# Eight store buffers in the expanding stages, and the layer 3 path product over 128 rows, in a four-layer graph network kernel

## The chip, the cores and the metric

The kernel runs on one core of one Trainium2 chip. The metric is the device time of one execution in microseconds (us), the median over runs. Busy times, waits and clocks come from one profiled execution.

## What is computed

The graph has 12500 nodes of 128 features and 212500 directed edges. Four layers each normalise the nodes, form a message per edge, add the messages up per node and add the result to the nodes. The change touches layers 2 and 3 (counted from 0):

```python
def _L2_gnn_ref(x, src_idx, dst_idx):
    x_j = x[src_idx]
    agg = jax.ops.segment_sum(x_j, dst_idx, num_segments=x.shape[0])
    return x + agg

def _L3_gnn_ref(x, sh, coeff, src, dst, ki, kj, ko):
    xg = x[src]                                   # [edges, 128]
    vals = coeff[None, :] * xg[:, ki] * sh[:, kj]  # [edges, 64]; sh is [edges, 16]
    msg = jnp.zeros((sh.shape[0], D_OUT), dtype=x.dtype).at[:, ko].add(vals)
    return jnp.zeros((x.shape[0], D_OUT), dtype=x.dtype).at[dst].add(msg)

h = jnp.maximum(_layernorm(x, axis=-1), 0.0)
x = x + _L2_gnn_ref(h, src, dst)
h = jnp.maximum(_layernorm(x, axis=-1), 0.0)
x = x + _L3_gnn_ref(h, edge_attr_16, ...)
```

## The kernel before

The nodes lie in SBUF as 98 windows of 128. The edges are sorted by source window and destination window and packed into chunks of four (K = G = 4); 128 chunks make a group, so a group is 512 edge places. There are 568 groups (N). Each stage is one block in which every engine runs its own loop over the groups, in steps of eight (`in_step`, DEEP = 8), and the engines meet only at semaphores. A pair such as `(3, path)` in a call of `in_step` says that an engine does this piece for the group three ahead. Matrix products are in float32, and TensorE carries out each one as two instructions, each with its own load of the stationary operand.

Layers 2 and 3 have two edge stages each.

**The expanding stage** (`expand_by_src`, lines 1746 to 1842) copies each edge's source row out to DRAM. For a group, VectorE turns the 512 place numbers (`f_places`, loaded four groups at a time) into a one-hot matrix `f_onehot_t` (`spread_out`, L1777, four groups ahead). TensorE multiplies it with the window's rows (`own`, L1801, four products, eight instructions) into one of four PSUM slots (`f_own_ps`). VectorE copies the first half of the slot (`take`, L1785) and ScalarE the second (L1816) into the buffer `f_out`, and SyncE stores the buffer (`store`, L1835) to `h_by_src` (layer 2, 256 KB a group) or `g_by_src` (layer 3, 128 KB). There are four buffers (SLOTS = 4). Both copies wait on the semaphore `stored` until the store from the same buffer, four groups earlier, has landed. VectorE works in order, so while its copy waits, its next one-hot matrix waits too. The loads of the places are issued on SyncE's queue as well, ahead of the store of every fourth group.

**The summing stage** (`sums_by_dst`, lines 1847 to 1989) fetches the rows in destination order and adds them up. In layer 3 it has one more product. For a group:

- GpSimd gathers the 128 KB of rows from `g_by_src` into `other` (printed as node_table, L1897), eight deep.
- SyncE loads the group's edge attributes `d_sh_t`, 64 rows (4 edges of a chunk x 16 attributes) x 128 chunks, eight deep (L1886).
- TensorE multiplies `d_sh_t` (stationary) with the constant `pick_sh` (64 rows x 256 columns) into `d_path_ps` (`path`, L1964, two instructions over 64 rows).
- VectorE multiplies that with the gathered rows to `d_value` (`weigh`, L1925) and makes a one-hot matrix of the destinations (L1914), which ScalarE widens to float32 (L1951).
- TensorE adds up with `d_value` stationary and the one-hot matrix moving (`sum_up`, L1975, eight instructions over 128 rows), and VectorE adds the result to `segment_sums` (L1159).

TensorE's order in a step is `sum_up` of group q+1, then `path` of group q+3. VectorE's order is add of group q, index of q+8, `weigh` of q+2, one-hot of q+3. The product's constant `pick_sh` is built once at the start of the program in `load_constants` (L378): column n of copy j has coeff[n] in row 16 j + kj[n] and zeros elsewhere.

After the layer 3 sums `update_nodes` maps the 64 summed paths to 128 features by a product over 64 rows (`u_out`, L1086).

Of the kernel before, what the change touches and what calls it, by code (L numbers as in the profile page):

```python
# [15 lines left out]
F32 = mybir.dt.float32  # L16
# [3 lines left out]
I32 = mybir.dt.int32  # L20
I16 = mybir.dt.int16
ALU = mybir.AluOpType
ACT = mybir.ActivationFunctionType
AX = mybir.AxisListType

P = 128
F = 128
K = 4
G = K
SLOTS = 4  # L30
DEEP = 8
BODY = G * DEEP
BANK = 512
NRBF, NEF, NSH, NPATH = 20, 32, 16, 64
# [14 lines left out]
NR, NS = NRBF + 1, NSH  # L49
# [33 lines left out]
def allocate(nc, ctx, m):  # L83
    def sb(name, shape, dt=F32):
        return ctx.enter_context(nc.sbuf_tensor(name, shape, dt))
# [58 lines left out]
    m.w2 = sb("w2", [F, F])  # L144
    m.b2 = sb("b2", [P, F])
    m.pick_in = sb("pick_in", [F, F])
    m.pick_sh = sb("pick_sh", [K * NS, K, NPATH])
    m.pick_out = sb("pick_out", [NPATH, F])

    def dram(name, shape, dt=F32):  # L150
# [14 lines left out]
def group_of(table, q, width):  # L165

    return table.rearrange("(g p) c -> p g c", p=P)[:, bass.ds(q, 1), 0:width].rearrange("p g c -> p (g c)")
# [99 lines left out]
def load_constants(nc, m, w):  # L267

    with ExitStack() as ctx:
# [3 lines left out]
        loaded, made, cast, dve = sem("c_loaded"), sem("c_made"), sem("c_cast"), sem("c_dve")  # L273
        iota_i = ctx.enter_context(nc.sbuf_tensor("iota_i", [P, P], I32))
        ki = ctx.enter_context(nc.sbuf_tensor("ki", [F, NPATH], I32))
        kj = ctx.enter_context(nc.sbuf_tensor("kj", [K * NS, NPATH], I32))
        ko = ctx.enter_context(nc.sbuf_tensor("ko", [NPATH, 1], I32))
        ki_f = ctx.enter_context(nc.sbuf_tensor("ki_f", [F, NPATH], F32))
        kj_f = ctx.enter_context(nc.sbuf_tensor("kj_f", [K * NS, NPATH], F32))
        ko_f = ctx.enter_context(nc.sbuf_tensor("ko_f", [NPATH, 1], F32))  # L280
        iota_f = ctx.enter_context(nc.sbuf_tensor("iota_f", [P, P], F32))
        place = ctx.enter_context(nc.sbuf_tensor("place", [P, 1], F32))
        sh_place = ctx.enter_context(nc.sbuf_tensor("sh_place", [P, K], F32))
        coeff = ctx.enter_context(nc.sbuf_tensor("coeff", [K * NS, NPATH], F32))
        b_f2 = ctx.enter_context(nc.sbuf_tensor("b_f2", [P, F], F32))
        rest = [ctx.enter_context(nc.sbuf_tensor(f"b_f2_rest{n}", [P, F], F32)) for n in range(2)]
        part = [ctx.enter_context(nc.sbuf_tensor(f"b_f2_part{n}", [P, F], BF16)) for n in range(3)]
# [3 lines left out]
        def rows(v, n):  # L291
            return v.rearrange("(a n) -> a n", a=1).to_broadcast([n, v.shape[0]])
# [6 lines left out]
            (m.w1_ba[:, 0:F], w["w1"][F:2 * F, :]), (m.w1_ba[:, F:2 * F], w["w1"][0:F, :]),  # L299
            (m.b1[:, :], rows(w["b1"], P)),  # L300
            (m.w2[:, :], w["w2"]), (m.b2[:, :], rows(w["b2"], P)),
            (ki[:, :], rows(w["ki"], F)), (kj[:, :], rows(w["kj"], K * NS)),
            (ko[:, :], w["ko"].rearrange("(n a) -> n a", a=1)), (coeff[:, :], rows(w["coeff"], K * NS)),
        ]
        transfers = 16 * len(loads)

# [24 lines left out]
        def _(v):  # L331
# [43 lines left out]
            v.wait_ge(dve, 3)  # L375
            v.tensor_scalar(m.pick_in[:, 0:NPATH], ki_f[:, :], place[:, 0:1], None, ALU.is_equal)
            for j in range(K):
                v.scalar_tensor_tensor(m.pick_sh[:, j, :], kj_f[:, :], sh_place[0:K * NS, j:j + 1], coeff[:, :],  # L378
                                       ALU.is_equal, ALU.mult)
            v.tensor_scalar(m.pick_out[:, :], iota_f[0:NPATH, :], ko_f[:, 0:1], None, ALU.is_equal)  # L380

# [1366 lines left out]
def expand_by_src(nc, m, layer, table, to, columns):  # L1748

    W, N = m.windows, m.groups  # L1750
    with ExitStack() as ctx:
        def sb(name, shape, dt=F32):
            return ctx.enter_context(nc.sbuf_tensor(name, shape, dt))

        places = sb(f"f_places_{layer}", [P, DEEP, G * P], U8)
        oh_t = sb(f"f_onehot_t_{layer}", [P, SLOTS, G * P])
        out = sb(f"f_out_{layer}", [P, SLOTS, G, columns])
        own_ps = [[ctx.enter_context(nc.psum_tensor(f"f_own_ps{b}{h}_{layer}", [P, BANK], F32))[:, 0:2 * F]
                   .rearrange("p (g f) -> p g f", g=2) for h in range(2)] for b in range(SLOTS)]
        stored = m.row_in  # L1760
        stored.use(SLOTS, 1)
        placed = m.placed
        placed.use(DEEP, 1)
        spread = Steps(nc, ctx, f"f_spread_{layer}", before=7)
# [5 lines left out]
        @block.vector  # L1770
        def _(v):
            def spread_out(q, k):
                quad = k - k % SLOTS

                v.wait_ge(placed.sems[quad], placed.after(q - k % SLOTS, quad))
                v.wait_ge(owned.sem, owned.before_reuse(q, SLOTS))
                v.tensor_scalar(oh_t[:, k % SLOTS, :], places[:, k, :], m.place1[:, 0:1], None, ALU.is_equal  # L1777
                                ).then_inc(spread.sem, 1)

            def take(q, k):  # L1780
                s = k % SLOTS

                v.wait_ge(stored.sems[s], stored.before(q, s))
                v.wait_ge(owned.sem, owned.after(q))
                v.tensor_copy(out[:, s, 0:2, :], own_ps[s][0][:, :, 0:columns]).then_inc(taken.sem, 1)  # L1785

            taken.start(v)
            spread.start(v)
            in_step(v, N, DEEP, (0, take), (4, spread_out))
# [19 lines left out]
        @block.scalar  # L1809
        def _(act):  # L1810
            def take(q, k):
                s = k % SLOTS

                act.wait_ge(stored.sems[s], stored.before(q, s))
                act.wait_ge(owned.sem, owned.after(q))
                act.activation(out[:, s, 2:4, :], own_ps[s][1][:, :, 0:columns], ACT.Copy).then_inc(taken_too.sem, 1)  # L1816

            taken_too.start(act)
            in_step(act, N, DEEP, (0, take))

        @block.sync
        def _(sp):
            def load_places(q, k):

                if k % SLOTS == 0:
                    wait_apart(m, sp, spread.sem, spread.before_reuse(q + SLOTS - 1, DEEP))
                    sp.dma_start(places[:, k:k + SLOTS, :].rearrange("p s e -> p (s e)"), places_of(m.sloc_rows, q, SLOTS)
                                 ).then_inc(placed.sems[k], 16)

            def store(q, k):  # L1830
                s = k % SLOTS

                wait_apart(m, sp, taken.sem, taken.after(q))
                wait_apart(m, sp, taken_too.sem, taken_too.after(q))
                sp.dma_start(group_of(to, q, G * columns), out[:, s, :, :].rearrange("p g f -> p (g f)")  # L1835
                             ).then_inc(stored.sems[s], 16)

            in_step(sp, N, DEEP, (DEEP, load_places), (0, store))
            for q in range(N - SLOTS, N):
                sp.wait_ge(stored.sems[q % SLOTS], stored.after(q, q % SLOTS))  # L1840
        stored.again(N)
        placed.again(N, SLOTS)

# [1 line left out]
def sums_by_dst(nc, m, layer, source, columns, weighted):  # L1845

    W, N = m.windows, m.groups
    with ExitStack() as ctx:
        def sb(name, shape, dt=F32):
            return ctx.enter_context(nc.sbuf_tensor(name, shape, dt))  # L1850
# [9 lines left out]
        sum_ps = [bank(f"d_sum_ps{b}_{layer}") for b in range(SLOTS)]  # L1860
        path_ps = [bank(f"d_path_ps{b}_{layer}") for b in range(2)]
        value = sb(f"d_value_{layer}", [P, 2, G + F // columns - 1, columns])
        sh_t = sb(f"d_sh_t_{layer}", [K * NS, DEEP, P])
        row_in = m.row_in
        row_in.use(DEEP, 1)
        came = m.moved
# [13 lines left out]
        if weighted:  # L1880
            @block.sync
            def _(sp):
                def load(q, k):

                    wait_apart(m, sp, pathed.sem, pathed.before_reuse(q, DEEP))
                    sp.dma_start(sh_t[:, k, :], m.sh_t.rearrange("(g c) e -> c g e", c=K * NS)[:, bass.ds(q, 1), :]  # L1886
                                 .rearrange("c g e -> c (g e)")).then_inc(row_in.sems[k], 16)

                in_step(sp, N, DEEP, (0, load))
# [14 lines left out]
        def _(v):  # L1904
# [31 lines left out]

            added.start(v)
            if weighted:
                v.memset(value[:, :, G:, :], 0.0).then_inc(padded, 1)
                valued.start(v)  # L1940
                in_step(v, N, DEEP, (0, add_summed), (DEEP, make_index), (2, weigh), (3, make_onehot))
            else:
                in_step(v, N, DEEP, (0, add_summed), (DEEP, make_index), (3, make_onehot))
# [169 lines left out]
```

## Time and profile before

| | |
|---|---|
| median of 3 runs | 10731.4 us (10729.41 to 10734.33) |
| the profiled execution's own time | 10773.28 us |
| its span, first to last instruction | 10771.5 us |
| mean granted TensorE clock | 0.897 |
| busy in the span: PE, PEld, DVE, ACT, POOL | 90%, 78%, 66%, 43%, 38% |
| layer 2 expanding stage | 6863 to 7503 us |
| layer 2 summing stage | 7511 to about 8158 us |
| layer 3 expanding stage | 8360 to 8906 us |
| layer 3 summing stage | 8912 to 10703 us |

PE is TensorE's products, PEld its loads of the stationary operand, which overlap PE; DVE is VectorE, ACT ScalarE, POOL GpSimd, SP SyncE. A granted clock of 1.00 is 2.4 GHz, 0.50 is 1.2 GHz. Busy times of PE include the pipelined tail of each product, so a busy PE is not one at its peak; what a product costs is read from the distance of starts. DMA share is the mean busy share of the core's 16 DMA engines. The time of the profiled execution lies 41.9 us above the median of the runs.

### The profile page before, as it was taken

To read this page: it belongs to the slowest core of one execution; us is meant where nothing else is said; L and a number is where in the kernel's file an instruction comes from. 1 tells how busy PE (TensorE), PEld (TensorE's weight loads), DVE (VectorE), ACT (ScalarE), POOL (GpSimd) and SP (SyncE) were. 2 spreads that over 40 slices of the span, in tenths; PEclk is the share of its full clock that TensorE was granted. 3 is DMA by queue.
4 is the path that set the end of the run, shared out by engine and by line. 5 is a ranking of instruction groups with operands and counts; after the bars stand their busy time and mean duration, and the time that the engine had idled before them with its cause. 6 is when DMAs were issued, how large, how long until landed. Compare 5 with 4: busy or idle time off the path is not lost. (4 is left out here: it accounts for less than half of the span.)

```text
span 10771.5 us, 295622 instructions
## 1 busy us (share of the span) xinstructions
PE 9736.8 (90%) x73830; PEld 8438.2 (78%) x73831; DVE 7150.4 (66%) x20458; ACT 4613.9 (43%) x11021; POOL 4048.2 (38%) x3959
## 2 busy tenths in 40 slices
PE   5399999999788888989998999798886999999999
PEld 4298888888677778968888999688775997777776
DVE  9577777777687888995557999666555663333333
ACT  0076666767566661042225666433554222222222
POOL 0077777777444441007770000000774003333332
PEclk9999999999899999999999999799999995555555
DMA  9966666666699998837886666488776662111122
GB/s 401 391 220 228 225 224 227 229 228 227 206 351 347 352 349 268 276 99 268 281 276 189 184 184 167 148 288 279 208 207 114 195 205 67 52 52 52 52 52 59
DMA packets 1688006, 2268.63 MB, mean 211 GB/s; under 512 B 400299, under 2 KB 1156947, under 8 KB 1675155
## 3 DMA queue, kind: packets, MB, share of 16 engines
q1 hardware_dynamic: 1444498, 1592.13, 45.9%
q0 software_dynamic: 243456, 675.91, 19.2%
q8 instruction: 21, 0.34, 0.0%
q14 instruction: 31, 0.25, 0.0%
HBM read 1014.07 MB, written 1253.25 MB: 210 GB/s over the span
## 5 line engine op out<-in xcount | busy, mean ns | idle before, releaser
L834 POOL DMA_INDIRECT edges_by_dst<-x_nodes,o_index x1664 | 1746.9, 1050 | 561.3 <-issue 393.5
L1951 ACT ACTIVATE d_onehot<-d_onehot_bf 128x512 f32<-128x512 bf16 x1136 | 756.8, 666 | 1797.2 <-PE d_sum_ps L1975 1410.1
L1897 POOL DMA_INDIRECT node_table<-h_by_src,d_index x568 | 544.1, 958 | 2018.0 <-DVE d_index L1908 1838.1
L1975 PEld LDWEIGHTS d_sum_ps<-d_onehot,d_value 128*128 128x128 f32 x4544 | 1010.6, 327 | 368.6 <-issue 364.7
L1897 POOL DMA_INDIRECT node_table<-g_by_src,d_index x568 | 568.4, 1001 | 1799.3 <-DVE d_value L1925 1176.1
L1159 DVE TENSOR_TENSOR segment_sums<-segment_sums,d_sum_ps 128x128 f32 (+1 forms) x1136 | 323.1, 284 | 1361.6 <-PE d_sum_ps L1975 1014.8
L1975 PE MATMUL d_sum_ps<-d_onehot,d_value 128*128 128x128 f32 x4544 | 1177.6, 441 | 0.0
L1582 POOL DMA_INDIRECT hidden_by_src<-segment_sums,c_index x568 | 588.2, 1036 | 970.4 <-DVE segment_sums L1530 782.8
L745 PE MATMUL o_look_ps<-node_table,o_onehot_t 98*128 98x196 f32 x3328 | 786.7, 361 | 31.5 <-DVE segment_sums L635 26.0
L1285 PE MATMUL a_own_ps<-node_table,segment_sums 128*128 x4544 | 649.6, 286 | 181.4 <-ACT segment_sums L1312 124.7
L1324 POOL DMA_INDIRECT messages_by_src<-segment_sums,a_index x568 | 559.9, 986 | 635.3 <-DVE segment_sums L1256 422.7
L1285 PEld LDWEIGHTS a_own_ps<-node_table,segment_sums 128*128 128x128 f32 x4544 | 550.3, 191 | 309.8 <-issue 304.4
L1981 PE MATMUL d_sum_ps<-node_table,d_onehot 128*128 128x128 f32 x4544 | 637.9, 286 | 126.2 <-DMA node_table<-h_by_src,d_index 100.2
L1816 ACT ACTIVATE f_out<-f_own_ps 128x256 f32<-128x256 f32 (+1 forms) x1136 | 376.0, 331 | 823.6 <-DMA h_by_src<-f_out 372.1
L1981 PEld LDWEIGHTS d_sum_ps<-node_table,d_onehot 128*128 128x128 f32 x4544 | 552.7, 192 | 211.5 <-issue 105.1
L1964 PE MATMUL d_path_ps<-pick_sh,d_sh_t 64*128 64x256 f32 x1136 | 692.5, 711 | 6.6 <-DMA d_sh_t<-sh_t 6.6
L1801 PE MATMUL f_own_ps<-segment_sums,f_onehot_t 128*128 x4544 | 583.8, 283 | 103.9 <-DVE f_onehot_t L1777 76.2
L1785 DVE COPY f_out<-f_own_ps 128x256 f32<-128x256 f32 (+1 forms) x1136 | 401.4, 353 | 395.0 <-DMA h_by_src<-f_out 186.1
L1801 PEld LDWEIGHTS f_own_ps<-segment_sums,f_onehot_t 128*128 128x128 f32 x4544 | 535.7, 192 | 152.1 <-issue 142.8
L1709 PE MATMUL e_own_ps<-node_table,e_onehot_t 128*128 x4544 | 601.8, 275 | 40.2 <-DVE e_onehot_t L1678 39.5
L745 PEld LDWEIGHTS o_look_ps<-node_table,o_onehot_t 98*128 98x128 f32 x3328 | 503.7, 191 | 155.7 <-DVE segment_sums L635 67.5
L1554 PE MATMUL c_sum_ps<-node_table,segment_sums 128*128 x4544 | 588.4, 282 | 27.9 <-issue 23.7
(227 smaller groups left out, 22656.4 us busy)
## 6 DMA issues: line engine op xcount, KB each, us to landing
a_rows_in<-edges_by_dst SPq DMA_DIRECT2D x568, 360.0 KB
edges_by_dst<-node_table SPq DMA_DIRECT2D x99, 2048.0 KB, 47.4
b_rows_in<-messages_by_src SPq DMA_DIRECT2D x568, 258.0 KB
messages_by_src<-node_table SPq DMA_DIRECT2D x416, 352.0 KB
e_hidden<-hidden_by_src SPq DMA_DIRECT2D x568, 256.0 KB
h_by_src<-f_out SPq DMA_DIRECT2D x568, 256.0 KB
hidden_by_src<-node_table SPq DMA_DIRECT2D x416, 349.5 KB
f_places<-sloc_rows SPq DMA_DIRECT2D x284, 256.0 KB, 3.9
```

Source lines behind the costliest of these rows:

```text
L745: pe.matmul(look_ps[:, at:at + 2 * W], oh_t[:, k % SLOTS, j * P:(j + 1) * P], m.before_unit[:, k % 2, j, :, :].rearrange("d c s -> d (c s) ...
L834: pool.indirect_dma_start(m.by_a, bass.IndirectOffsetOnAxis(ap=index[:, k, j:j + 1], axis=0), rows[:, k, j, 0:SENT], None).then_inc(sent.s ...
L1285: last = pe.matmul(own_ps[s][:, j * F:(j + 1) * F], oh_t[:, s, j * P:(j + 1) * P], m.table[:, bass.ds(window, 1), :].rearrange("p w f -> p ...
L1554: last = pe.matmul(sum_ps[s % 2][:, j, n, :], oh_t[:, s % 2, at:at + P], m.table[:, bass.ds(window, 1), :].rearrange("p w f -> p (w f)"), ...
L1582: pool.indirect_dma_start(m.by_b1, bass.IndirectOffsetOnAxis(ap=index[:, s, n:n + 1], axis=0), out[:, s, n, :, :].rearrange("p g f -> p (g ...
L1709: last = pe.matmul(own_ps[b][:, j * F:(j + 1) * F], oh_t[:, b, j * P:(j + 1) * P], m.table[:, bass.ds(window, 1), :].rearrange("p w f -> p ...
L1801: last = pe.matmul(own_ps[s][j // 2][:, j % 2, :], oh_t[:, s, j * P:(j + 1) * P], table[:, bass.ds(window, 1), 0:F].rearrange("p w f -> p ...
L1897: pool.indirect_dma_start(other[:, k, :, :].rearrange("p g c -> p (g c)"), None, source, bass.IndirectOffsetOnAxis(ap=index[:, k, :], axis ...
L1951: act.activation(oh[:, k % 2, :, :], oh_bf[:, k % 2, :, :].rearrange("p n g -> p g n"), ACT.Copy).then_inc(widened.sem, 1)
L1964: pe.matmul(path_ps[b][:, 0:G * columns], sh_t[:, k, :], m.pick_sh[:, :, :].rearrange("c g f -> c (g f)"), start=True, stop=True).then_inc ...
L1975: last = pe.matmul(sum_ps[k % SLOTS][:, 0:P], value[:, b, j:j + F // columns, :].rearrange("p g f -> p (g f)"), oh[:, b, j, :], start=j == ...
L1981: last = pe.matmul(sum_ps[k % SLOTS][:, 0:columns], oh[:, b, j, :], other[:, k, j, :], start=j == 0, stop=j == G - 1)
```

## The change

It has two parts.

1. The buffer `f_out` of the expanding stages has eight slots (DEEP) instead of four, with one semaphore for each, so both copies wait for the store of eight groups earlier. The PSUM slots stay four.
2. The path product of layer 3 runs over 128 rows instead of 64. `d_sh_t` and `pick_sh` get 128 partitions. The load still fills rows 0 to 63 of `d_sh_t`; VectorE fills rows 64 to 127 with zeros once, at the start of the stage. The upper rows of `pick_sh` come out as zeros by the same formula. `kj`, `kj_f` and `coeff` are loaded and cast over 128 partitions.

```diff
-    m.pick_sh = sb("pick_sh", [K * NS, K, NPATH])
+    m.pick_sh = sb("pick_sh", [P, K, NPATH])
@@ load_constants
-        kj = ctx.enter_context(nc.sbuf_tensor("kj", [K * NS, NPATH], I32))
+        kj = ctx.enter_context(nc.sbuf_tensor("kj", [P, NPATH], I32))
...
-                v.scalar_tensor_tensor(m.pick_sh[:, j, :], kj_f[:, :], sh_place[0:K * NS, j:j + 1], coeff[:, :],
+                v.scalar_tensor_tensor(m.pick_sh[:, j, :], kj_f[:, :], sh_place[:, j:j + 1], coeff[:, :],
                                        ALU.is_equal, ALU.mult)
@@ expand_by_src
-        out = sb(f"f_out_{layer}", [P, SLOTS, G, columns])
+        out = sb(f"f_out_{layer}", [P, DEEP, G, columns])
...
-        stored.use(SLOTS, 1)
+        stored.use(DEEP, 1)
...
-                v.wait_ge(stored.sems[s], stored.before(q, s))
+                v.wait_ge(stored.sems[k], stored.before(q, k))
                 v.wait_ge(owned.sem, owned.after(q))
-                v.tensor_copy(out[:, s, 0:2, :], own_ps[s][0][:, :, 0:columns]).then_inc(taken.sem, 1)
+                v.tensor_copy(out[:, k, 0:2, :], own_ps[s][0][:, :, 0:columns]).then_inc(taken.sem, 1)
...
-                sp.dma_start(group_of(to, q, G * columns), out[:, s, :, :].rearrange("p g f -> p (g f)")
-                             ).then_inc(stored.sems[s], 16)
+                sp.dma_start(group_of(to, q, G * columns), out[:, k, :, :].rearrange("p g f -> p (g f)")
+                             ).then_inc(stored.sems[k], 16)
@@ sums_by_dst
-        sh_t = sb(f"d_sh_t_{layer}", [K * NS, DEEP, P])
+        sh_t = sb(f"d_sh_t_{layer}", [P, DEEP, P])
...
-                    sp.dma_start(sh_t[:, k, :], m.sh_t.rearrange("(g c) e -> c g e", c=K * NS)[:, bass.ds(q, 1), :]
+                    sp.dma_start(sh_t[0:K * NS, k, :], m.sh_t.rearrange("(g c) e -> c g e", c=K * NS)[:, bass.ds(q, 1), :]
...
             if weighted:
+                v.memset(sh_t[K * NS:P, :, :], 0.0)
                 v.memset(value[:, :, G:, :], 0.0).then_inc(padded, 1)
```

The ScalarE copy (L1811) and the last waits of SyncE are changed in the same way. No instruction of a group's work is added, removed or moved on any engine; the one fill is new.

## Rows read from the trace of the kernel before

**Rows 1.** Windows by stage: length, busy us (instructions) of PE, PEld, DVE, ACT, POOL; PEclk, DMA, GB/s.
```profile
5850.00:6600.00 750.00, 750.00 (x6717) 750.00 (x6716) 700.94 (x1680) 503.98 (x840) 0.00 (x0) 1.00 0.66 183
6863.00:7503.00 640.00, 583.48 (x4544) 535.37 (x4543) 426.27 (x1134) 218.04 (x568) 0.00 (x0) 1.00 0.84 289
7511.00:8135.00 624.00, 548.53 (x3936) 476.13 (x3936) 358.01 (x1473) 330.46 (x492) 473.66 (x494) 1.00 0.72 207
8360.00:8906.00 546.00, 535.09 (x4544) 520.08 (x4543) 364.93 (x1133) 157.45 (x567) 0.00 (x0) 1.00 0.66 203
8912.00:10703.00 1791.00, 1790.34 (x5680) 1293.97 (x5680) 628.84 (x2263) 374.90 (x567) 567.36 (x567) 0.50 0.20 52
```

**Rows 2.** Lines, us 8912 to 10703, layer 3 sums: busy us, mean ns | idle before.
```profile
L1975 PEld LDWEIGHTS d_sum_ps<-d_onehot,d_value 128*128 128x128 f32 x4544 | 1010.6, 327 | 368.6 <-issue 364.7 <-DVE segment_sums L1159 3.9
...
L1897 POOL DMA_INDIRECT node_table<-g_by_src,d_index x567 | 567.4, 1001 | 1203.5 <-DVE d_value L1925 1176.1 <-DVE d_index L1908 24.3 <-issue 3.0
...
L1964 PEld LDWEIGHTS d_path_ps<-pick_sh,d_sh_t 64*128 64x128 f32 x1136 | 283.4, 309 | 134.5 <-issue 134.5
L1925 DVE TENSOR_TENSOR d_value<-d_path_ps,node_table 128x256 f32<-128x256 f32 x568 | 241.2, 425 | 149.6 <-PE d_path_ps L1964 146.5 <-DMA node_table<-g_by_src,d_index 3.0
```

**Rows 3.** Timeline of one group there: start us, us, engine, line, count [idle before].
```profile
9503.48 0.50 PEld L1964 LDWEIGHTS d_path_ps<-pick_sh,d_sh_t 64*128 64x128 f32 x2 [0.22 <-issue]
...
9504.63 1.78 PEld L1975 LDWEIGHTS d_sum_ps<-d_onehot,d_value 128*128 128x128 f32 x8 [0.65 <-issue]
...
9506.64 0.50 PEld L1964 LDWEIGHTS d_path_ps<-pick_sh,d_sh_t 64*128 64x128 f32 x2 [0.23 <-issue]
```

**Rows 4.** Timeline, TensorE, projection of layer 1: full-row products at either clock.
```profile
4780.08 1.06 PE L957 MATMUL p_prod<-w_ba,p_h_t 128*128 128x256 f32 x2
4780.94 0.42 PE L951 MATMUL p_turn<-ident,p_h 128*128 128x128 f32 x1
...
4784.81 0.60 PE L957 MATMUL p_prod<-w_ba,p_h_t 128*128 128x256 f32 x2
4785.24 0.27 PE L951 MATMUL p_turn<-ident,p_h 128*128 128x128 f32 x1
```

**Rows 5.** Timeline, TensorE, layer 1's terms: products over 32 and over 128 rows.
```profile
4862.24 3.78 PE L1554 MATMUL c_sum_ps<-node_table,segment_sums 128*128 x16
4865.95 0.76 PE L1547 MATMUL c_sum_ps<-segment_sums 32*128 32x128 f32 x16
```

**Rows 6.** Timeline, TensorE, into and out of the layer 3 sums.
```profile
8912.22 1.19 PE L1964 MATMUL d_path_ps<-pick_sh,d_sh_t 64*128 64x256 f32 x2 [6.13 <-DMA d_sh_t<-sh_t]
...
10699.75 3.53 PE L1975 MATMUL d_sum_ps<-d_onehot,d_value 128*128 128x128 f32 x16
...
10706.46 40.44 PE L1086 MATMUL u_out<-pick_out,u_sums 64*128 64x128 f32 x188 [0.16 <-DVE x_nodes L1134]
```

**Rows 7.** Windows around rows 4 and 6: the granted clock stands after POOL.
```profile
4778.00:4784.00 6.00, 6.00 (x17) 4.25 (x18) 3.42 (x14) 3.81 (x10) 0.00 (x0) 0.50 0.07 22
4785.00:4789.00 4.00, 4.00 (x20) 2.78 (x20) 3.97 (x20) 3.24 (x8) 0.00 (x0) 1.00 0.29 84
8906.00:8912.00 6.00, 0.09 (x1) 0.00 (x0) 1.22 (x10) 0.94 (x2) 1.02 (x2) 0.91 0.18 62
10703.00:10706.00 3.00, 1.20 (x10) 1.03 (x9) 0.59 (x3) 1.25 (x6) 0.00 (x0) 1.00 0.00 0
10707.00:10746.00 39.00, 39.00 (x185) 39.00 (x184) 26.10 (x91) 27.83 (x90) 0.00 (x0) 0.50 0.00 0
```

**Rows 8.** Waits, us 6870 to 7480, layer 2 expanding: total us, times, longest.
```profile
ACT f_out L1816 <- DMA h_by_src<-f_out: 357.0, 475, 3.4
DVE f_out L1785 <- DMA h_by_src<-f_out: 178.7, 119, 2.7
...
PE f_own_ps L1801 <- DVE f_onehot_t L1777: 27.2, 56, 1.3
```

**Rows 9.** Lines, us 8900 to 8912: the one fill at the start of the layer 3 sums.
```profile
L1939 DVE MEMSET d_value<- 128x128 f32 x1 | 0.2, 165 | 3.1 <-PEq L1751 3.1
```

More of the change, by code:

```diff
@@ L275, in load_constants @@
         ki = ctx.enter_context(nc.sbuf_tensor("ki", [F, NPATH], I32))
-        kj = ctx.enter_context(nc.sbuf_tensor("kj", [K * NS, NPATH], I32))
+        kj = ctx.enter_context(nc.sbuf_tensor("kj", [P, NPATH], I32))
         ko = ctx.enter_context(nc.sbuf_tensor("ko", [NPATH, 1], I32))
         ki_f = ctx.enter_context(nc.sbuf_tensor("ki_f", [F, NPATH], F32))
-        kj_f = ctx.enter_context(nc.sbuf_tensor("kj_f", [K * NS, NPATH], F32))
+        kj_f = ctx.enter_context(nc.sbuf_tensor("kj_f", [P, NPATH], F32))
         ko_f = ctx.enter_context(nc.sbuf_tensor("ko_f", [NPATH, 1], F32))
@@ L283, in load_constants @@
         sh_place = ctx.enter_context(nc.sbuf_tensor("sh_place", [P, K], F32))
-        coeff = ctx.enter_context(nc.sbuf_tensor("coeff", [K * NS, NPATH], F32))
+        coeff = ctx.enter_context(nc.sbuf_tensor("coeff", [P, NPATH], F32))
         b_f2 = ctx.enter_context(nc.sbuf_tensor("b_f2", [P, F], F32))
@@ L301, in load_constants @@
             (m.w2[:, :], w["w2"]), (m.b2[:, :], rows(w["b2"], P)),
-            (ki[:, :], rows(w["ki"], F)), (kj[:, :], rows(w["kj"], K * NS)),
-            (ko[:, :], w["ko"].rearrange("(n a) -> n a", a=1)), (coeff[:, :], rows(w["coeff"], K * NS)),
+            (ki[:, :], rows(w["ki"], F)), (kj[:, :], rows(w["kj"], P)),
+            (ko[:, :], w["ko"].rearrange("(n a) -> n a", a=1)), (coeff[:, :], rows(w["coeff"], P)),
         ]
@@ L1812, in take @@
                 s = k % SLOTS
-                act.wait_ge(stored.sems[s], stored.before(q, s))
+                act.wait_ge(stored.sems[k], stored.before(q, k))
                 act.wait_ge(owned.sem, owned.after(q))
-                act.activation(out[:, s, 2:4, :], own_ps[s][1][:, :, 0:columns], ACT.Copy).then_inc(taken_too.sem, 1)
+                act.activation(out[:, k, 2:4, :], own_ps[s][1][:, :, 0:columns], ACT.Copy).then_inc(taken_too.sem, 1)
             taken_too.start(act)
@@ L1830, in store @@
             def store(q, k):
-                s = k % SLOTS
                 wait_apart(m, sp, taken.sem, taken.after(q))
                 wait_apart(m, sp, taken_too.sem, taken_too.after(q))
-                sp.dma_start(group_of(to, q, G * columns), out[:, s, :, :].rearrange("p g f -> p (g f)")
-                             ).then_inc(stored.sems[s], 16)
+                sp.dma_start(group_of(to, q, G * columns), out[:, k, :, :].rearrange("p g f -> p (g f)")
+                             ).then_inc(stored.sems[k], 16)
             in_step(sp, N, DEEP, (DEEP, load_places), (0, store))
-            for q in range(N - SLOTS, N):
-                sp.wait_ge(stored.sems[q % SLOTS], stored.after(q, q % SLOTS))
+            for q in range(N - DEEP, N):
+                sp.wait_ge(stored.sems[q % DEEP], stored.after(q, q % DEEP))
         stored.again(N)
```

## The prediction

> **What bounds the kernel now.** The page's strip of the granted clock comes first: it stands at 9 tenths or more nearly everywhere and at 5 tenths in the last sixth of the span. The windows by stage then say which stage that is [rows 1]: the layer 3 sums, 1791 us with TensorE busy in 1790.34 of them at a granted clock of 0.50, that is at 1.2 GHz. All other stages listed run at 1.00. Nothing else is near a limit there: VectorE is busy for 628.84 us, GpSimd for 567.36 us, the DMA engines for 0.20 of the time. A group takes 1791 / 568 = 3.15 us, and it is all TensorE. The timeline of one group [rows 3] splits it: from the path product's first load to the sums' first load 1.15 us, from there to the next path product 2.01 us. The expanding stages are next. Layer 2's takes 640 us (1.127 us a group), with TensorE's loads busy for 535.37 us and DMA at 0.84; the waits [rows 8] show VectorE standing still for 178.7 us and ScalarE for 357.0 us until a store has landed, and TensorE then waiting for the one-hot matrix that VectorE could not make. Layer 3's takes 546 us, DMA 0.66 [rows 1].
>
> **Part two, step 1: why is the clock low?** The reader is to compare three places. (a) The clock fell when TensorE stood idle for 6.13 us between the two stages [rows 6, 7]. It never came back in 1791 us of unbroken work, in which products over 64 rows and over 128 rows alternate. (b) In the update that follows, 188 instructions over 64 rows run back to back for 40.44 us [rows 6] and the clock stays at 0.50 in the window 10707 to 10746 [rows 7]. (c) In the projection of layer 1, products over 128 rows run back to back at the same rate, and the clock is up about 6 us after they began [rows 4, 7]. Between the two, at 10699.75, sixteen instructions of `sum_up` run with no path product among them [rows 6], and the clock is at 1.00 right behind them, in the window 10703 to 10706 [rows 7]: it is the path product, not the nearly empty one-hot matrix, that holds the clock down. A product over 64 rows does not count for the clock as one over 128 does. With 128 rows in all ten instructions the stage is like (c), and I expect the clock up within some 10 us and then held, as in the layer 2 sums, where TensorE even waits for its rows between groups and the clock is 1.00 [rows 1]. What is against it: the added rows are zeros, and if the chip counts what switches and not which rows are used, nothing changes. The one-hot operand of `sum_up` is nearly all zeros and counted, so I hold that unlikely.
>
> The Trainium skill ("TensorE: Matmul & The Clock Gate", the section on the HAM clock gate) has the clock follow how busy TensorE has been of late, and names no row count. By that alone this stage, never idle, would already run at full clock; the trace contradicts it, and the result by it would be rival A.
>
> **Step 2: what a group costs then.** Prices of products with equal rows: two 256-column instructions take 4784.81 to 4785.24 = 0.43 us at full clock and 4780.08 to 4780.94 = 0.86 us at half [rows 4]; a 128-column one takes 750 / 6717 = 0.112 us at full clock in the window 5850 to 6600 [rows 1], and 40.44 / 188 = 0.215 us at half [rows 6]. At half clock the group should so cost 0.86 + 8 x 0.215 = 2.58 us; it costs 3.16, which leaves 0.29 us on the path product and 0.29 us on the sums. The same excess is in layer 1's terms, where 16 instructions over 128 rows follow some over 32: 4862.24 to 4865.95 = 3.71 us against 16 x 0.215 = 3.44 [rows 5]. I read it as the price of changing the number of rows, paid twice a group and gone with the change. So TensorE needs 0.43 + 8 x 0.112 = 1.33 us. GpSimd is as near: a gather takes 1.00 us here [rows 2], and in the layer 2 sums one comes every 624 / 494 = 1.26 us though it is busy for 473.66 / 494 = 0.96 [rows 1], so 0.30 more: 1.30 us. VectorE needs 628.84 / 568 = 1.11 us, ScalarE 0.66. Bounds for the group: 1.30 us from below (GpSimd), from above 1.33 + 2 x 0.29 = 1.91 us (the changes of rows stay and do not shrink), with half of today's 3.15, 1.58 us, between them. TensorE's own 1.33 is the nearest row; since GpSimd and TensorE lie so close I add 0.07 and take 1.40 us. The stage goes from 1791 to 568 x 1.40 = 795 us: **-996 us** (-1053 at 1.30, -894 at 1.58, -706 at 1.91). What bounds it next: TensorE with GpSimd just behind.
>
> **Step 3: small edits.** The fill of 64 rows x 1024 columns stands ahead of the first index on VectorE, and the first gather waits for it. A fill of 128 columns took 165 ns over 128 rows [rows 9]; eight times the columns make at most 1.3 us, once: **+1 us**. The wider constants are loaded and built at the very start, with the same number of instructions and columns: nothing, and 1 us if the cover is gone. The update stage may start with the clock up; 98 steps cannot give back more than 98 x 0.1 = 10 us, and I count nothing since its 64-row products lose the clock again [rows 7].
>
> **Part one: eight buffers.** Each copy waits for the store four groups back, on VectorE, with `spread_out` queued behind it, and TensorE waits for that. With eight buffers the copy runs on until the PSUM slots or the places bind. Floors for layer 2: the DMA engines are busy for 0.84 x 640 = 538 us; TensorE needs 4544 x 0.112 = 509 us [rows 1]. So the gain lies between 0 (the queue is the true limit already, and the wait only moves eight groups on) and 640 - 509 = 131 us. I take 560 us, 4% above the DMA floor: **-80 us**. For layer 3 the DMA floor is 0.66 x 546 = 360 us, TensorE's 509: between 0 and -37, and I take **-21 us**, since TensorE hardly waits there. What is late next is the load of places, which queues behind more stores.
>
> **Sum.** -996 + 1 - 80 - 21 = -1096 us. On the profiled execution's 10773 that is 9677; the median of the runs is 42 lower, so **9635 us**, about 10% faster.
>
> **The rivals.**
> A. *The clock stays at 0.50* because zero rows do not count. For: nothing in the trace shows a product with empty rows. Against: step 1. The stage then takes 568 x 2.58 = 1465 us if the row changes vanish (10731 - 326 - 101 + 1 = 10305 us), or its 1791 (10631 us). 0.11.
> B. *The clock rises, but the group is held by the row excess or by a chain through VectorE*: 1.58 to 1.91 us a group, 9737 to 9925 us. 0.10, most of it inside my range.
> C. *Slower: the path product's weight loads come into the open.* Today the path product's loads start 0.23 us after the sums' last load ended [rows 3], while the last product over 128 rows still runs. If it could no longer do so once it uses the same rows, two loads of 309 ns [rows 2] add 0.62 us to a group: +351 us, at a clock still low, so 10731 + 351 - 101 = 10981 us. It decides from 0.18 us a group (101 / 568). Against: in the window 5850 to 6600 all products have 128 rows and the loads are busy in 750 of 750 us beside the products [rows 1]. 0.04. The Trainium skill (the same page, section on packing small matmuls) says that a load overlaps a running product only where their row groups differ, which speaks against this change; by that window the trace does not agree.
> D. *Nothing of note*: neither the clock nor the stores respond. 10731 us. 0.03.
>
> **How the numbers follow.** My forecast has 0.72 and B 0.10. The low end takes all floors: 10731 - 1053 - 131 - 37 = 9510, so 9500. The high end is B with 1.85 us a group, 10731 - 740 - 101 = 9890, so 9900; A, C and D, 0.18 in all, stay outside. A measurement of this kernel tells about 0.2% (21 us) from no change. Faster by more: forecast, A and B, 0.93. Within: D, 0.03. Slower: C, 0.04.
>
> **What would show it.** In the changed profile the strip of the granted clock should read 9 or 10 tenths up to the last slice or two; the sums' window 1.00, with a start-to-start of 1.3 to 1.5 us a group, GpSimd's wait for `d_value` gone and replaced by "issue"; the idle time ahead of the 128-row loads, 0.65 us at `sum_up` [rows 3], near zero. The expanding stages should lose the waits on the stores and show a DMA share of 0.9 or more in layer 2. The prediction is wrong if the window shows 0.50 (A), if the clock is 1.00 but the idle of [rows 3] stays (B), or if layer 2's expanding stage keeps its 640 us with the same wait on stores (the queue was the limit).

## The result and the profile after

| | before | after |
|---|---|---|
| median of 4 runs | 10730.4 us | 9707.3 us (9706.2 to 9727.8) |
| ratio, 95% interval | | 0.9051, 0.9035 to 0.9066 |
| span of the profiled execution | 10771.5 us | 9704.4 us |
| mean granted TensorE clock | 0.897 | 0.977 |
| layer 2 expanding stage, first to last product | 639.9 us | 596.6 us |
| layer 3 expanding stage | 546.3 us | 548.9 us |
| layer 3 sums | 1790.8 us | 798.6 us |

The change makes the kernel 1023 us, or 9.5%, faster. The page's strip of the granted clock in forty slices, after:

```profile
PEclk9999999999989999999999999998899999999998
```

The seven slices at 5 tenths of before are gone, and no slice is below 8. The windows by stage, with the columns of [rows 1]: layer 2's expanding stage, layer 3's, the layer 3 sums as a whole, then 13 us near their start, 645 us of their middle, the last 130 us, and the update of layer 3. The last row is the update of layer 1, which comes ahead of all of these and which the change does not touch.

```profile
6837.00:7433.00 596.00, 572.76 (x4542) 531.83 (x4542) 466.18 (x1133) 217.91 (x567) 0.00 (x0) 1.00 0.89 310
8282.00:8831.00 549.00, 537.60 (x4544) 520.42 (x4544) 392.00 (x1134) 157.42 (x567) 0.00 (x0) 1.00 0.63 202
8838.00:9636.00 798.00, 780.39 (x5675) 702.74 (x5676) 624.27 (x2262) 383.80 (x567) 541.11 (x567) 1.00 0.51 117
8842.00:8855.00 13.00, 13.00 (x94) 11.99 (x93) 9.28 (x35) 6.07 (x9) 10.04 (x10) 0.96 0.46 128
8855.00:9500.00 645.00, 645.00 (x4771) 590.76 (x4771) 526.86 (x1909) 323.06 (x477) 455.79 (x479) 1.00 0.43 121
9500.00:9630.00 130.00, 112.92 (x762) 92.10 (x762) 82.88 (x304) 51.30 (x76) 72.19 (x76) 1.00 0.94 94
9642.00:9679.00 37.00, 37.00 (x176) 37.00 (x175) 24.97 (x87) 26.50 (x86) 0.00 (x0) 0.50 0.00 0
6720.00:6789.00 69.00, 66.05 (x210) 44.06 (x210) 65.92 (x283) 20.05 (x65) 0.00 (x0) 0.50 0.00 0
```

The sums' window stands at a granted clock of 1.00 where [rows 1] has 0.50. The clock is up within the first microseconds (0.96 in the window from 8842 to 8855). The update of layer 3 with its 64-row products is at 0.50 as before [rows 7]. So is the update of layer 1, before and after, and all its products have 128 rows: there TensorE has pauses, and its loads are busy for 44.06 of 69 us. A clock of 0.50 alone therefore does not tell that rows are the reason. TensorE's loads in the sums, with the columns of [rows 3]:

```profile
9100.89 0.30 PEld L1964 LDWEIGHTS d_path_ps<-pick_sh,d_sh_t 128*128 128x128 f32 x2
9101.28 1.02 PEld L1975 LDWEIGHTS d_sum_ps<-d_onehot,d_value 128*128 128x128 f32 x8
9102.22 0.30 PEld L1964 LDWEIGHTS d_path_ps<-pick_sh,d_sh_t 128*128 128x128 f32 x2
9102.55 1.08 PEld L1975 LDWEIGHTS d_sum_ps<-d_onehot,d_value 128*128 128x128 f32 x8
```

From one path product to the next 9102.22 - 9100.89 = 1.33 us, where it was 3.16, and the loads follow one another without the 0.65 us of idle time ahead of the 128-row ones [rows 3]. From the first groups to 9500 a group takes 1.35 us (4771 instructions, ten to a group, in 645 us). The groups of the last 130 us take 1.71 us, with the DMA engines at 0.94 for 94 GB/s; layer 2's sums end in the same way before and after (0.99 for 148 GB/s before, in the window from 8135 to 8267; 0.99 for 152 GB/s after, from 8100 to 8190). What makes the last gathers dear was not tried.

The lines of the sums, columns of [rows 2]:

```profile
L1975 PEld LDWEIGHTS d_sum_ps<-d_onehot,d_value 128*128 128x128 f32 x4544 | 575.7, 191 | 94.2 <-DVE d_value L1924 53.1 <-issue 4.4
L1896 POOL DMA_INDIRECT node_table<-g_by_src,d_index x567 | 541.4, 955 | 249.9 <-DVE d_value L1924 142.1 <-issue 62.9 <-DVE d_index L1907 44.9
...
L1924 DVE TENSOR_TENSOR d_value<-d_path_ps,node_table 128x256 f32<-128x256 f32 x568 | 241.1, 424 | 58.1 <-DMA node_table<-g_by_src,d_index 29.8 <-PE d_path_ps L1964 10.0 <-PE d_sum_ps L1975 0.7
...
L1964 PEld LDWEIGHTS d_path_ps<-pick_sh,d_sh_t 128*128 128x128 f32 x1136 | 173.1, 193 | 8.0 <-issue 8.0
```

The idle time ahead of the gathers fell from 1203.5 us [rows 2] to 249.9, and a load of the path product from 309 ns to 193. The waits in layer 2's expanding stage, columns of [rows 8]:

```profile
ACT f_out L1816 <- PE f_own_ps L1801: 370.2, 558, 1.4
DVE f_out L1785 <- PE f_own_ps L1801: 54.4, 183, 0.8
...
DVE f_onehot_t L1777 <- DMA f_places<-sloc_rows: 47.5, 102, 1.0
...
PE f_own_ps L1801 <- DVE f_onehot_t L1777: 4.9, 18, 0.4
```

The waits on stores are gone from both engines. Both copies now wait for TensorE's products. VectorE also waits for the load of places, 47.5 us; [rows 8] shows no such wait. TensorE itself waits little for the one-hot matrix, 4.9 us.

The executions differ by some 40 us in a stage that the change does not touch (the last product of L756, in the ordering of the edges, starts at 2776.0 us in the profile of before, at 2738.7 in the one of after, and in between in the experiments). Where an experiment is about tens of microseconds, the length of its stage in the profile says more than the time of the program.

### The profile page after: what moved, and what is told of

Its sections match the earlier page's. It is cut to its first block and busy times, and to the rows that moved or that the text cites. A ratio compares the mean times of both kernels' runs of the same rounds, so it can differ in the third digit from the quotient of the medians.

```text
span 9704.4 us, 295345 instructions
## 1 busy us (share of the span) xinstructions
PE 8703.6 (90%) x73830; PEld 7834.6 (81%) x73831; DVE 7223.2 (74%) x20459; ACT 4621.7 (48%) x11021; POOL 3987.5 (41%) x3959
## 5 line engine op out<-in xcount | busy, mean ns | idle before, releaser
L834 POOL DMA_INDIRECT edges_by_dst<-x_nodes,o_index x1664 | 1710.7, 1028 | 560.3 <-issue 393.9
L1896 POOL DMA_INDIRECT node_table<-g_by_src,d_index x568 | 542.4, 955 | 848.5 <-DVE d_index L1907 643.5
L1975 PEld LDWEIGHTS d_sum_ps<-d_onehot,d_value 128*128 128x128 f32 x4544 | 575.7, 191 | 94.2 <-DVE d_value L1924 53.1
L1975 PE MATMUL d_sum_ps<-d_onehot,d_value 128*128 128x128 f32 x4544 | 611.0, 277 | 17.2 <-DVE d_value L1924 16.6
L1777 DVE TENSOR_SCALAR f_onehot_t<-f_places,place_from 128x512 f32<-128x512 uint8 x1136 | 543.5, 479 | 100.0 <-DMA f_places<-sloc_rows 94.3
L1720 PE MATMUL e_sum_ps<-e_hidden,e_onehot 128*128 128x129 f32 x4544 | 600.8, 274 | 0.3 <-issue 0.3
```

Source lines behind the costliest of these rows:

```text
L834: pool.indirect_dma_start(m.by_a, bass.IndirectOffsetOnAxis(ap=index[:, k, j:j + 1], axis=0), rows[:, k, j, 0:SENT], None).then_inc(sent.s ...
L1720: last = pe.matmul(sum_ps[k % SLOTS][:, 0:F + 1], oh[:, k % 2, j, :], hid[:, k, j, :], start=j == 0, stop=j == G - 1)
L1896: pool.indirect_dma_start(other[:, k, :, :].rearrange("p g c -> p (g c)"), None, source, bass.IndirectOffsetOnAxis(ap=index[:, k, :], axis ...
L1975: last = pe.matmul(sum_ps[k % SLOTS][:, 0:P], value[:, b, j:j + F // columns, :].rearrange("p g f -> p (g f)"), oh[:, b, j, :], start=j == ...
```

## Experiments

### One part alone

The first run has only the 128 rows, the second only the eight buffers.

> Only part two: the kernel before with the path product over 128 rows, four store buffers. My theory: the layer 3 sums take 799 us as in the changed kernel and everything else stays, so 10730 - 992 = about 9740 us, with the layer 2 expanding stage still at 640 us and its waits on stores back. Rival (the two parts need each other, for example because the stores of the expanding stage hold up the gathers): the sums stay above 850 us, 9800 us or more.

> Only part one: eight store buffers, path product over 64 rows. My theory: layer 2's expanding stage 597 us instead of 640, layer 3's unchanged at 546 to 549, the layer 3 sums at clock 0.50 in 1791 us: 10730 - 43 = about 10687 us. Rival (the prediction's sizes were right and the changed kernel hides them): 10730 - 101 = 10629 us. Second rival (the 43 us of one profile are chance): 10730 us.

Measured: 9756.5 us for the rows alone, ratio 0.907 (0.9054 to 0.9087); 10702.2 us for the buffers alone, ratio 0.9955 (0.9943 to 0.9967), which is 48 us of the 10754.5 us that the kernel before took beside them. Expanding stages of the buffers alone, each with its first and last start:

```profile
L1801 PE MATMUL f_own_ps<-segment_sums,f_onehot_t x4544: 273/275/575, 6836.5 to 7440.7; 128*128 x198
...
L1801 PE MATMUL f_own_ps<-node_table,f_onehot_t x4544: 274/275/577, 8292.4 to 8836.7; 128*128 x198
```

Layer 2's stage is 604 us long (640 before), layer 3's 544 (546 before). With the rows alone they are 639 and 548 us, and the sums 799 us. By the stages the parts add: the buffers are worth 36 us in layer 2 here and 43 in the changed kernel, and nothing in layer 3. By the whole times they are worth 48 us alone and about 20 on top of the rows (0.907 against 0.9051, whose intervals overlap), so their share is known to some tens of microseconds only.

### 64 rows, but the clock already up

The edit is against the kernel before: 64 rows, four store buffers, and 40 full-row products (80 instructions) ahead of the sums.

```diff
                 pathed.start(pe)
+                for _n in range(40):
+                    pe.matmul(sum_ps[SLOTS - 1][:, 0:P], m.ident[:, :], m.ident[:, :], start=True, stop=True)
                 in_step(pe, N, DEEP, (1, sum_up), (3, path))
```

> The kernel before with 40 extra products over 128 rows (80 instructions, results thrown away) on TensorE at the start of the layer 3 sums, so that the clock is up when the path products over 64 rows begin. Theory 1 (the 64 rows only keep the clock from rising, but once up it stays): the clock holds at 1.00, a group costs 1.33 us plus two changes of row count, 0.2 to 0.29 us each, so 1.7 to 1.9 us, and the time is 9700 to 9830 us. Theory 2 (the clock also needs the 128 rows to stay up): it is up for some microseconds and falls back, 10730 us within 10. The profile's row of the granted clock and the idle time ahead of the 128-row loads decide.

Measured: 9940.2 us, ratio 0.9247 (0.9227 to 0.9266). Windows of the extra products' middle and of the sums, and the loads in the sums:

```profile
8876.00:8881.00 5.00, 5.00 (x47) 5.00 (x47) 0.00 (x0) 0.00 (x0) 3.75 (x4) 1.00 0.51 131
8884.00:9855.00 971.00, 969.54 (x5658) 713.68 (x5656) 623.52 (x2257) 375.74 (x566) 531.08 (x561) 1.00 0.42 95
```

```profile
9300.08 0.97 PEld L1975 LDWEIGHTS d_sum_ps<-d_onehot,d_value 128*128 128x128 f32 x8 [0.33 <-issue]
9301.17 0.29 PEld L1964 LDWEIGHTS d_path_ps<-pick_sh,d_sh_t 64*128 64x128 f32 x2
9301.80 0.97 PEld L1975 LDWEIGHTS d_sum_ps<-d_onehot,d_value 128*128 128x128 f32 x8 [0.33 <-issue]
9302.89 0.29 PEld L1964 LDWEIGHTS d_path_ps<-pick_sh,d_sh_t 64*128 64x128 f32 x2
```

The clock reads 1.00 over the whole 971 us, with the same 64-row path product as before the change. So theory 1 holds, and my step 1 said too much: in this mixture the 64-row products do not pull the clock down, they only keep it from coming back once it has fallen. The remaining price is in the loads: 0.33 us of idle time ahead of the 128-row loads, and 9302.89 - 9301.17 = 1.72 us a group against 1.33. That is 0.39 us, 0.19 to 0.20 for each change between 64 and 128 rows. The time that I had written beside theory 1 was added up wrongly: with 1.7 to 1.9 us a group the sum is 10730 - 1791 + 568 x 1.7 = 9905 to 10018 us, and the measured one lies in it.

### 96 rows

```diff
-                v.memset(sh_t[K * NS:P, :, :], 0.0)
+                v.memset(sh_t[K * NS:96, :, :], 0.0)
...
-                pe.matmul(path_ps[b][:, 0:G * columns], sh_t[:, k, :], m.pick_sh[:, :, :]
+                pe.matmul(path_ps[b][:, 0:G * columns], sh_t[0:96, k, :], m.pick_sh[0:96, :, :]
```

> The changed kernel with the path product over 96 rows instead of 128. Theory 1 (every row count other than 128 pays the change of rows, and the clock wants used rows): the clock rises if 96 rows count for enough, and a group then costs 1.33 us plus two changes of rows, 1.7 to 1.9 us: about 9950 us. If 96 rows are too few for the clock: 10690 us, as with 64 rows. Theory 2 (the change of rows costs nothing, and what was lost before was the half clock alone): the clock rises and a group costs 1.35 us, 9710 us.

Measured: 9727.5 us, ratio 0.9049 (0.9031 to 0.9067), as the changed kernel's 0.9051. TensorE's first groups of the sums:

```profile
8847.23 1.19 PE L1964 MATMUL d_path_ps<-pick_sh,d_sh_t 96*128 96x256 f32 x2 [7.29 <-DMA d_sh_t<-sh_t]
...
8849.75 1.92 PE L1975 MATMUL d_sum_ps<-d_onehot,d_value 128*128 128x128 f32 x8
...
8852.32 1.91 PE L1975 MATMUL d_sum_ps<-d_onehot,d_value 128*128 128x128 f32 x8
...
8854.88 1.24 PE L1975 MATMUL d_sum_ps<-d_onehot,d_value 128*128 128x128 f32 x8
...
8856.38 1.05 PE L1975 MATMUL d_sum_ps<-d_onehot,d_value 128*128 128x128 f32 x8
...
8857.71 1.05 PE L1975 MATMUL d_sum_ps<-d_onehot,d_value 128*128 128x128 f32 x8
```

Two things are to be seen. At half clock a group takes 8852.32 - 8849.75 = 2.57 us, not the 3.15 of 64 rows: 96 and 128 rows follow each other without a stall. And the clock comes up at about 8855, where the durations drop from 1.91 to 1.05 us, and a group takes 1.33 us. For 96 rows theory 2 has the time right. As general statements both fail: theory 1's "every row count other than 128 pays the change of rows" by this run, theory 2's "the change of rows costs nothing" by the run before, where 64 rows pay it at full clock.

### The stalls put back, with 128 rows in the path product

```diff
+                pe.matmul(path_ps[b][:, G * columns:G * columns + 8], sh_t[0:K * NS, k, :], m.pick_sh[0:K * NS, 0, 0:8],
+                          start=True, stop=True)
                 pe.matmul(path_ps[b][:, 0:G * columns], sh_t[:, k, :], m.pick_sh[:, :, :]
```

> The changed kernel with one more product a group: over 64 rows and 8 columns, ahead of the path product, into unused PSUM columns. It brings back the two places a group where a 64-row instruction meets 128-row ones, with their stall of 0.19 us (full clock) or 0.29 us (half), while the path product itself keeps 128 rows. Theory 1 (the clock did not rise because the path product used 64 rows): the clock rises as in the changed kernel, a group costs about 1.33 + 0.38 us and some for the small product, 1.75 us, the time is 9707 + 568 x 0.40 = about 9935 us. Theory 2 (the clock did not rise because of the stalls between the instructions): it stays at 0.50, a group costs 3.2 us or more, the time is 10750 us or more.

Measured: 9948.7 us, ratio 0.9279 (0.9251 to 0.9308). First groups, and the window of 900 us that follows:

```profile
8844.76 1.22 PE L1966 MATMUL d_path_ps<-pick_sh,d_sh_t 128*128 128x256 f32 x2
8845.77 1.92 PE L1977 MATMUL d_sum_ps<-d_onehot,d_value 128*128 128x128 f32 x8
...
8848.14 1.22 PE L1966 MATMUL d_path_ps<-pick_sh,d_sh_t 128*128 128x256 f32 x2
8849.15 1.11 PE L1977 MATMUL d_sum_ps<-d_onehot,d_value 128*128 128x128 f32 x8
...
8850.51 0.70 PE L1966 MATMUL d_path_ps<-pick_sh,d_sh_t 128*128 128x256 f32 x2
...
8852.34 0.70 PE L1966 MATMUL d_path_ps<-pick_sh,d_sh_t 128*128 128x256 f32 x2
```

```profile
8900.00:9800.00 900.00, 900.00 (x5887) 805.24 (x5887) 543.35 (x1963) 326.97 (x491) 463.17 (x491) 1.00 0.32 89
```

The 128-row path product takes 1.22 us to 8848.14 and 0.70 from 8850.51 on: the clock is up some 7 us after the stage began and stays, with two meetings of 64 and 128 rows in every group. While the clock was low, a group was no shorter than before the change (8848.14 - 8844.76 = 3.38 us against 3.15), and the clock rose all the same. So neither the meetings nor the presence of a 64-row product kept the clock down; what is left is the path product's own 64 rows. Layer 1's terms agree: 16 instructions over 32 rows alternate there with 16 over 128, and the clock came up right behind the first 16 full-row ones (0.50 from 4862 to 4866, 0.99 from 4866 to 4872 in the profile of before). At full clock the group costs 1.83 us (8852.34 - 8850.51), 0.50 more than 1.33, for the stalls and the small product together. The run does not part the two, so it does not show that the stalls came back in full.

### The update over 128 rows

```diff
-    m.pick_out = sb("pick_out", [NPATH, F])
+    m.pick_out = sb("pick_out", [P, F])
...
+            v.memset(m.pick_out[NPATH:P, :], 0.0)
...
-    rows_of = NPATH if layer == 3 else P
+    rows_of = P
```

> The changed kernel with the product of layer 3's update over 128 rows too (64 rows of the operands are zeros). It has 196 instructions in 41 us. Theory 1 (rows decide whether the clock stays and rises): the clock stays at 1.00 in this stage or comes back at once, and ScalarE or VectorE bound it at 0.31 us a window: 98 x 0.31 = 30 us instead of 41, so 9697 us. Theory 2 (the clock falls for another reason, the gap between the stages): it stays at 0.50 and nothing changes.

Measured: 9692.3 us, ratio 0.9035 (0.9013 to 0.9056), not apart from the changed kernel's 0.9051. The stage itself tells more. The first two rows are the changed kernel with its 64-row update, the other four this run:

```profile
9640.00:9642.00 2.00, 1.84 (x12) 1.68 (x13) 1.35 (x6) 1.52 (x7) 0.00 (x0) 0.92 0.00 0
9642.00:9644.00 2.00, 2.00 (x12) 2.00 (x11) 1.28 (x5) 1.42 (x5) 0.00 (x0) 0.50 0.00 0
...
9638.00:9640.00 2.00, 1.84 (x14) 1.68 (x14) 1.31 (x5) 1.58 (x7) 0.00 (x0) 0.91 0.00 0
9640.00:9642.00 2.00, 2.00 (x11) 2.00 (x11) 1.31 (x6) 1.42 (x6) 0.00 (x0) 0.50 0.00 0
9642.00:9644.00 2.00, 2.00 (x13) 1.83 (x13) 1.50 (x7) 1.52 (x6) 0.00 (x0) 0.73 0.00 0
9642.00:9670.00 28.00, 24.90 (x164) 21.66 (x164) 21.32 (x83) 21.94 (x83) 0.00 (x0) 0.98 0.00 0
```

From 9642 to 9670 the clock is 0.98, where the changed kernel has 0.50 in the window from 9642 to 9679. The products' starts run from 9637.8 to 9671.4 us, 33.6 us, where they took 40.8: 7 us won, 3 fewer than I had said. But the clock fell here too: 128 rows did not keep it up, it was at 0.50 from 9640 to 9642 and back within some 3 us of its fall. With 64 rows it fell and stayed down to the end of the stage, in all eight profiles that entered the update at 1.00. So the rows decide whether the clock comes back; that they bring about the fall is not shown. In all of these profiles TensorE stands idle for 1.80 us just ahead of the stage. In the two runs of "The gains together", which have the 128-row update as well, the clock did not fall, and why is open.

### The loads of places on another queue

```diff
-            in_step(act, N, DEEP, (0, take))
+            in_step(act, N, DEEP, (0, take), (DEEP, load_places))
...
-            in_step(sp, N, DEEP, (DEEP, load_places), (0, store))
+            in_step(sp, N, DEEP, (0, store))
```

> The changed kernel with the loads of the places issued on ScalarE's DMA queue instead of SyncE's, behind which the stores go. Theory 1 (with eight buffers the loads of places are late because they queue behind up to eight stores): VectorE's 47 us of waits on places in layer 2's expanding stage vanish and the stage falls from 597 us to 545 to 570. Theory 2 (the DMA engines serve both queues from the same backlog): the wait stays and the stage stays at 590 to 600 us. Layer 3's expanding stage, which hardly waits for places (0.6 us), stays at 546 to 549 us by both.

Measured: 9753.8 us, ratio 0.9102 (0.9078 to 0.9125), slower than the changed kernel. Waits of layer 2's stage, and windows of both stages:

```profile
DVE f_onehot_t L1777 <- DMA f_places<-sloc_rows: 40.9, 77, 1.0
```

```profile
6831.00:7439.00 608.00, 585.11 (x4542) 536.52 (x4542) 462.35 (x1133) 217.27 (x567) 0.00 (x0) 1.00 0.87 304
8289.00:8870.00 581.00, 557.92 (x4542) 528.82 (x4542) 388.19 (x1132) 157.10 (x567) 0.00 (x0) 1.00 0.61 191
```

A miss. The wait for places is 40.9 us where it was 47.5, and a load of places takes 4.6 us from issue to landing (median, layer 2's stage) where it took 4.5 behind the stores of eight buffers and 4.6 behind those of four. So the queue in front of them was not the reason. Theory 2, the backlog of the DMA engines, keeps the wait but not the lengths that it gave for the stages. Another rival was not tried: the buffer of places holds eight groups, and each load waits until VectorE is through with four, so it has four groups to land in. That is 4 x 596.6 / 568 = 4.20 us in layer 2, less than 4.5. In layer 3 it is 3.87 us against a landing of 3.5, and there the wait was 0.6 us (in the run with 16 groups a turn below, where four groups last 3.69 us and a load takes 3.6, VectorE waits 146.8 us for places in layer 3, at no cost to TensorE). And the stages became longer, 609 and 582 us, layer 3's by 33. ScalarE now waits on VectorE's progress and issues the loads between its copies, and the copies release TensorE's PSUM slots; that this is the cause is only inferred.

### More groups to a turn of TensorE's loop

```diff
             def own(q, k):
+                k = k % DEEP
                 s = k % SLOTS
...
-            in_step(pe, N, DEEP, (1, own))
+            in_step(pe, N, 2 * DEEP, (1, own))
```

> The changed kernel with TensorE's loop in the expanding stages written out over 16 groups a turn instead of 8. Theory 1 (layer 3's expanding stage is held by TensorE: 8 x 0.112 us a group and 0.3 to 0.5 us of idle once in 8 groups, at the turn of its loop): half the turns go, the stage falls from 549 by 35 x 0.4 = 14 us to about 535 us. Theory 2 (the idle time every 8 groups comes from the stores or the places, which also repeat with a period of 8): it stays at 546 to 549 us.

Measured: 9661.1 us, ratio 0.9012 (0.8991 to 0.9032). TensorE's loads in layer 3's expanding stage, the changed kernel first, then this one:

```profile
8507.20 7.22 PEld L1801 LDWEIGHTS f_own_ps<-node_table,f_onehot_t 128*128 128x128 f32 x64 [0.27 <-issue]
8514.84 7.44 PEld L1801 LDWEIGHTS f_own_ps<-node_table,f_onehot_t 128*128 128x128 f32 x64 [0.42 <-issue]
8522.51 7.23 PEld L1801 LDWEIGHTS f_own_ps<-node_table,f_onehot_t 128*128 128x128 f32 x64 [0.23 <-issue]
```

```profile
8514.02 14.50 PEld L1802 LDWEIGHTS f_own_ps<-node_table,f_onehot_t 128*128 128x128 f32 x128 [0.18 <-issue]
8528.79 29.24 PEld L1802 LDWEIGHTS f_own_ps<-node_table,f_onehot_t 128*128 128x128 f32 x256 [0.26 <-issue]
8558.18 1.86 PEld L1802 LDWEIGHTS f_own_ps<-node_table,f_onehot_t 128*128 128x128 f32 x16 [0.16 <-issue]
```

After the change the loads run mostly in pieces of 64 (eight groups) with 0.23 to 0.42 us between them; with 16 groups a turn, in pieces of 128 and 256. The idle time ahead of TensorE's loads for which the profile shows no wait, in layer 3's stage, the changed kernel first:

```profile
PEld f_own_ps L1801 <- issue: 24.9, 74, 0.5
PEld f_own_ps L1802 <- issue: 4.8, 19, 0.6
```

The stage is 524.7 us long instead of 548.9, layer 2's 579.7 instead of 596.6. So TensorE's own program held layer 3's stage, and the stores did not. The sum behind theory 1 does not hold, though. It gave 14 us, for half the turns; the stage lost 24, and the idle time fell by 20, to a fifth and not to a half. A fixed price of a turn is also against the stage of 5850 to 6600 [rows 1]: TensorE's loop has eight groups a turn there too, and its loads are busy in 750 of 750 us. What makes the pause after 64 loads here is open.

### The gains together

Both runs have the update over 128 rows; the first 16 groups a turn, the second 32.

> Both gains on top of the changed kernel: TensorE's loop over 16 groups a turn in the expanding stages, and the update of layer 3 over 128 rows. They lie in different stages, so they add: 24 us in layer 3's expanding stage, 17 in layer 2's and 7 in the update, 9707 - 48 = about 9660 us. If they do not add: 9680 or more.

> As the run before with 32 groups a turn. Theory 1 (a turn of the loop costs TensorE 0.3 to 0.7 us): 18 turns fewer, 5 to 12 us off each expanding stage, layer 3's at about 515 us, near the floor of 4544 x 0.112 = 509. Theory 2 (what was won with 16 was the wait for some other thing with that period, or the longer code has its own cost): no shorter than with 16, 525 us.

Measured: 9674.4 us, ratio 0.9000 (0.8987 to 0.9013), and 9675.4 us, ratio 0.8998 (0.8986 to 0.9010). That is what adding the gains asks for: the forecast of 9660 us beside 10730 is 0.9003 (the kernel before took 10749.3 us next to these runs, which is why the time itself is above 9660). Both are 0.6% ahead of the changed kernel by the ratios, whose intervals just part; from each other, and from the run with 16 groups a turn alone (0.9012, 0.8991 to 0.9032), they are not apart. Layer 3's expanding stage is 524.9 us with 16 and 525.5 with 32, layer 2's 581 and 583: from 16 to 32 groups a turn nothing was won, as theory 2 has it, and the 0.115 us an instruction that is left is not a matter of the loop. The update takes 33 us at a clock of 1.00.

## Why the prediction was right, and where its sizes were off

**The clock (part two, step 1).** The place and the outcome were right: 96 or 128 rows, the upper ones all zeros, and the clock comes up. The reason was put too strongly. "It is the path product, not the nearly empty one-hot matrix, that holds the clock down" should have said: that keeps it from rising. With the clock up at the start, 64-row path products among 128-row ones ran at 1.00 for 971 us. The row that the sentence leaned on, a clock of 1.00 right behind sixteen instructions without a path product [rows 6, 7], was partly luck: with the buffers alone the same sixteen instructions end the sums, from 10630.29 on, and the clock was still 0.50 in every window up to 10640. The claim stands by the runs with 96 and with 128 rows, not by that row. Of the update the prediction said that 64-row products "lose the clock again"; with 128 rows it fell there too, in one of three profiles, and came back. The fall itself went with TensorE's idle time between the stages [rows 6], and after the change it fell there as well (6.73 us of idle time, 1.19 us for the first path pair), only to come back in a few groups. The section of the Trainium skill that I weighed ("TensorE: Matmul & The Clock Gate", on the HAM clock gate), which goes by how busy TensorE is, fits the idle time; it does not tell a stage of 64 and 128 rows from one of 128. These runs do: 0.50 for 1791 us against 1.00 for 798.

**The group (step 2).** The sum at full clock, 0.43 + 8 x 0.112 = 1.33 us, was exact: 1.33 in the timeline, 1.35 over 645 us. The stage gave 992 us against a term of 996, but partly by luck: the 0.07 us that I added for GpSimd and TensorE lying close is really 0.02 us in the long part and 0.38 us a group in the last 130 us, of which I knew nothing. There VectorE waits 25.9 us for gathered rows to land and TensorE's loads 35.2 us for VectorE, in the 130 us; it is not that two engines lie close. "The price of changing the number of rows" failed as a general statement: 96 to 128 costs nothing, 64 to 128 costs 0.19 us at full clock and, as read, 0.29 at half. Its use here was right, since the change takes away just that. Of the 992 us, the 64-row kernel with the clock up gets 1791 - 975 = 816. The other 176 go with the stalls; 568 x 0.39 would be 221, but in the last groups both kernels take about as long (1.71 us a group after the change, 1.73 with 64 rows at full clock).

**The fill (step 3).** 912 ns, against "at most 1.3 us".

**The buffers (part one).** This is the term that was mis-sized: -43 us measured for layer 2 against -80, and +3 for layer 3 against -21, 61 of the 72 us by which 9635 missed 9707. For layer 3 the floor failed, TensorE's 4544 x 0.112 us. It was taken from a stage whose loads never paused, and layer 3's stage has a pause after every 64 loads; it was at its real floor before the change, and the waits on stores there held up nobody. For layer 2 the step that failed was the choice of 4% above the DMA floor of 538 us: the stage came to 597, and the DMA share rose to 0.89, not to the 0.96 that 560 us would have needed. TensorE's pauses are part of what is left there (17 us went with 16 groups a turn); the rest is open. The wait for stores did turn into one for places, as foreseen, but not because they queue "behind more stores": their landing took 4.6 us before and 4.5 after.

**The rivals.** A (clock stays low) and D (nothing) are out. B's stall is real with 64 rows and absent with 96 or 128. C (weight loads in the open) is out: the idle time ahead of the path product's loads fell from 134.5 us [rows 2] to 8.0.

## What to carry to other kernels

Where a stage runs TensorE without a pause and its granted clock is 0.50, look at the rows of each product before looking at waits: padding a 64-row product with 32 or 64 rows of zeros cost 1 us and gave back some 990. If padding is impossible, a burst of full-row products ahead of the stage is worth a try; here it gave most of it (816 us). And before paying for more buffers, ask whether the engine that bounds the stage ever waited: the stores' waits of VectorE and ScalarE looked large in both stages and were worth 43 us in one and nothing in the other.

## What the runs showed that was not expected

- The clock's rise and its fall ask for different things: ten instructions a group, two of them over 64 rows, never raised the clock in 1791 us and never lost it in 971.
- In the update of layer 3 the clock fell with 64 rows and once with 128; it came back only with 128.
- Products over 64 rows and over 128 rows in turn stall TensorE by 0.19 us a change at full clock and 0.29 us at half (3.15 us a group against 2.57 with 96 rows, two changes); 96 and 128 rows do not.
- In layer 3's expanding stage TensorE's loads paused for 0.23 to 0.42 us after every eight groups, one turn of its loop; with twice the groups a turn the stage lost 24 us, with four times nothing more, and another stage with the same loop has no such pause.
